# Softmax shares carried in the expert rows, gathers that add, and the last group's rows placed earlier

**Trace summary.** The page is one execution under the profiler, slowest core; times in us unless marked ns, Lnnn a source line. Parts: engine busy times, 40 slices in busy tenths (PEclk is TensorE's granted clock), DMA queues, the critical chain, the costliest instruction groups (busy, mean ns, idle before and its releaser), DMA issues. The chain is left out here.

```text
span 1469.5 us, 27762 instructions
## 1 busy us (share of the span) xinstructions
PE 1248.0 (85%) x7917; PEld 811.4 (55%) x7971; DVE 906.4 (62%) x2890; ACT 712.9 (49%) x1370; POOL 856.9 (58%) x1056
## 2 busy tenths in 40 slices
PE   5999993999999258988988899689999399988876
PEld 2565652777777034555545455346566277666653
DVE  5777763222222479999999997368777434346646
ACT  1111110666666048988988888411111066556550
POOL 1476664444444776777777742136666557777761
PEclk9999997999999579999999999879999799999998
DMA  9993323899898311111111100033233378899985
GB/s 367 394 400 127 110 90 121 254 300 296 284 298 272 107 41 47 37 50 36 41 45 36 43 7 1 21 144 110 92 111 121 110 246 279 263 316 361 355 312 176
DMA packets 111701, 250.54 MB, mean 170 GB/s; under 512 B 23184, under 2 KB 56592, under 8 KB 110224
## 3 DMA queue, kind: packets, MB, share of 16 engines
q0 software_dynamic: 43008, 127.71, 25.3%
q1 hardware_dynamic: 61136, 106.47, 21.4%
q10 hardware_dynamic: 7488, 15.57, 3.2%
HBM read 134.58 MB, written 115.08 MB: 170 GB/s over the span
## 5 line engine op out<-in xcount | busy, mean ns | idle before, releaser
L253 POOL DMA_INDIRECT sorted_x<-r_xn,rows x256 | 257.7, 1007 | 188.3 <-DVE rows L353 102.4
L761 POOL DMA_INDIRECT results<-e_y,e_dest x192 | 187.0, 974 | 78.8 <-issue 46.0
L796 PE MATMUL e_p_u<-up,e_xT 128*128 x1536 | 209.0, 280 | 6.2 <-ACT e_hT L852 4.8
L796 PEld LDWEIGHTS e_p_u<-up,e_xT 128*128 128x128 f32 x1536 | 190.1, 195 | 11.6 <-issue 11.1
L1340 DVE TENSOR_REDUCE a_mx<-a_p_s 128x2 f32<-128x512 f32 x256 | 172.3, 682 | 14.7 <-PE a_p_s L1595 13.0
L788 PE MATMUL e_p_x<-ident,e_xt 128*128 128x128 f32 x768 | 128.9, 292 | 60.6 <-DMA e_xt<-sorted_x 58.1
L859 ACT ACTIVATE e_y<-e_p_y 128x512 f32<-128x512 f32 x192 | 114.7, 597 | 115.2 <-PE e_p_y L811 62.5
L492 ACT ACTIVATE r_hT<-r_p_g 128x512 f32<-128x512 f32 x60 | 35.8, 597 | 274.7 <-PE r_p_u L524 274.7
L1494 ACT ACTIVATE a_prob<-a_p_e 128x512 f32<-128x512 f32 x256 | 148.8, 606 | 8.7 <-PE a_p_e L1606 4.6
L788 PEld LDWEIGHTS e_p_x<-ident,e_xt 128*128 128x128 f32 x768 | 83.3, 144 | 125.8 <-DMA e_xt<-sorted_x 72.4
L841 ACT ACTIVATE e_xT<-e_p_x 128x512 f32<-128x512 f32 x192 | 114.4, 596 | 71.6 <-PE e_p_x L788 60.5
(11 more groups left out here) (209 smaller groups left out, 2316.6 us busy)
## 6 DMA issues: line engine op xcount, KB each, us to landing
sorted_x<-r_scratch SPq DMA_DIRECT2D x48, 528.0 KB, 16.5
e_xt<-sorted_x POOLq DMA_DIRECT2D x96, 264.0 KB, 4.3
e_xt<-sorted_x SPq DMA_DIRECT2D x96, 264.0 KB
e_dn<-in_dn SPq DMA_DIRECT2D x384, 64.0 KB, 3.3
results<-e_y POOLq DMA_DIRECT2D x96, 256.0 KB, 3.6
yk<-results ACTq DMA_DIRECT2D x24, 512.0 KB
up<-in_up SPq DMA_DIRECT2D x2, 4096.0 KB, 20.4
up<-in_up SPq DMA_DIRECT2D x8, 1024.0 KB, 5.1
```

Source lines behind the costliest of these rows:

```text
L253: pool.indirect_dma_start(io.sorted_x[:, :], bass.IndirectOffsetOnAxis(ap=st.rows[:, k, t:t + 1], axis=0), xn[:, t, :], None).then_inc(sca ...
L761: pool.indirect_dma_start(io.results[:, :], bass.IndirectOffsetOnAxis(ap=dest[:, i:i + 1], axis=0), y[p % 4][:, j, :], None).then_inc(y_ou ...
L796: last = nc.tensor.matmul(p_u[b][:, j * P:(j + 1) * P], xT[b][:, j, c, :], st.up[:, ds(at[j] + c * 2 * F, 2 * F)], start=(c == 0), stop=(c ...
```

**Starting point.**

| what | value |
|---|---|
| median of 3 runs | 1477.63 us (1475.01 to 1477.64) |
| profiled execution, its own time | 1471.32 us |
| its span | 1469.5 us |
| busy: PE, DVE, ACT, POOL | 1248.0, 906.4, 712.9, 856.9 us |
| DMA moved | 250.54 MB |

**Task.**

```python
# x: (16, 256, 256) f32; E, F, K = 64, 64, 4; shared hidden 2 * 256; 16 query heads, 8 key heads of 16
def ffn(x):                          # on 4096 tokens
    scores = softmax(x @ router_w)
    idx = top_k(x @ router_w + router_bias, 4)
    w = scores[idx] / scores[idx].sum()          # shares of the four experts
    routed = sum_k w_k * (silu(x @ wg[e_k]) * (x @ wu[e_k])) @ wd[e_k]
    shared = sum_s (silu(x @ swg[s]) * (x @ swu[s])) @ swd[s]
    return routed + shared

x = x + 0.5 * ffn(layernorm(x))
x = x + attention(layernorm(x))      # per batch of 256 tokens: rotary q, k
x = x + 0.5 * ffn(layernorm(x))
```

**Change tried.**

1. In the first layer each group's shares are computed in its own turn (through tanh, so that ScalarE keeps its table) and written into the row's last four columns. The expert stretch picks the row's own share and multiplies it into the gate. The results are then ready to be added.
2. Attention's gathers add into the residual in the DMA (`compute_op=ALU.add`), and `combine` on VectorE is gone. The gathers of three batches are issued inside the expert stretch. Each waits for the one before on the same tile.
3. In attention two operations move from GpSimd to VectorE (`add_turned`, the key copies), and one copy of `qkT` from ScalarE to VectorE.
4. In both routings the last group's rows are placed ahead of its shared expert. In the second layer that shared expert moves from the last stretch into the routing.
5. The second expert stretch adds six groups of results in place of five.

```diff
-EARLY = 5
+EARLY = 6
+AHEAD = 3
@@ route_and_shared, VectorE
+            def shift_group(g):
+                its = chosen[:, :, g * GT:(g + 1) * GT]
+                link(nc.vector.tensor_reduce(best[:, 0:GT], its.rearrange("p k t -> p t k"), AX.X, ALU.max))
+                nc.vector.tensor_tensor(its, its, best[:, 0:GT].unsqueeze(1).broadcast_to([P, K, GT]),
+                                        ALU.subtract).then_inc(routed, 1)
+            def share_group(g):
+                th, tot_g = ex[:, :, g * GT:(g + 1) * GT], tot[:, 0:GT]
+                v.wait_ge(ex_done, g + 1)
+                link(nc.vector.tensor_scalar(under, th, -1.0, 1.0, ALU.mult, ALU.add))
+                link(nc.vector.reciprocal(under, under))
+                link(nc.vector.scalar_tensor_tensor(th, th, 1.0, under, ALU.add, ALU.mult))
+                link(nc.vector.tensor_reduce(tot_g, th.rearrange("p k t -> p t k"), AX.X, ALU.add))
+                link(nc.vector.tensor_scalar(tot_g, tot_g, 2.0, None, ALU.mult))
+                link(nc.vector.reciprocal(tot_g, tot_g))
+                nc.vector.tensor_tensor(xn[:, g * GT:(g + 1) * GT, D + K:XW].rearrange("p t k -> p k t"), th,
+                                        tot_g.unsqueeze(1).broadcast_to([P, K, GT]), ALU.mult).then_inc(shared_out, 1)
@@ route_and_shared, TensorE, first layer
+                g = NG - 1
+                up(g - 1, 3)
+                up(g, 0)
+                count(g)
+                up(g, 1)
+                base(g)
+                down(g - 1, 0)
+                planes(g)
+                down(g - 1, 1)
+                up(g, 2)
+                up(g, 3)
@@ experts, GpSimd
+            def add_early(t, k):
+                g, b = t // GT, t // TB
+                if k == 0:
+                    for q in range(4):
+                        pool.wait_ge(y_out[q], bounds[g] // 8 * 16)
+                wait(pool, st.got_rows[t % (2 * TB)], (b // 2 * K + k) * 16)
+                pool.indirect_dma_start(st.x[:, t * D:(t + 1) * D], None, io.results[0:bounds[g] * P, :],
+                                        bass.IndirectOffsetOnAxis(ap=st.rows[:, k, t:t + 1], axis=0),
+                                        compute_op=ALU.add).then_inc(st.got_rows[t % (2 * TB)], 16)
@@ the loop over pairs
+                    i = (p - bounds[0] // 2 - 4) // 2
+                    if p % 2 == 0 and 0 <= i < AHEAD * TB * K:
+                        add_early(*((i % GT, i // GT) if i < GT * K else (GT + i % TB, (i - GT * K) // TB)))
@@ experts, VectorE, first layer
+                    for j in range(2):
+                        last = nc.vector.scalar_tensor_tensor(h[b][:, j, :], sg[b][:, j, :], share[q][:, j:j + 1],
+                                                              p_u[b][:, j * P + F:(j + 1) * P], ALU.mult, ALU.mult)
+            def shares(s, q):
+                if real(s) and not scatters:
+                    b = q % 2
+                    v.wait_ge(x_in[q], (s - q) * 4 + 16)
+                    nc.vector.tensor_tensor(ours[b], xt[q][:, :, D:D + K], tag of s, ALU.is_equal).then_inc(share_link, 1)
+                    nc.vector.tensor_tensor(ours[b], ours[b], xt[q][:, :, D + K:XW], ALU.mult).then_inc(share_link, 1)
+                    nc.vector.tensor_reduce(share[q][:, :], ours[b][:, :, :], AX.X, ALU.add).then_inc(share_link, 1)
@@ combine_and_store: late group's up, silu, gate, down and add_shared removed
+            for g in (EARLY, last):
+                for h in range(2):
+                    add_results(g, h)
@@ attention, GpSimd
-            def add_turned(p, j):
...
+            def take(b, par, k):
+                if there(b) and b >= AHEAD:
+                    for j in range(TB):
+                        t = TB * b + j
+                        wait(pool, got[TB * par + j], (b // 2 * K + k) * 16)
+                        pool.indirect_dma_start(X[:, t * D:(t + 1) * D], None, io.results[0:NX * P, :],
+                                                bass.IndirectOffsetOnAxis(ap=st.rows[:, k, t:t + 1], axis=0),
+                                                compute_op=ALU.add).then_inc(got[TB * par + j], 16)
             def stage(s, par):
-                take(s + 3, 1 - par, (0, 1, 2))
-                add_turned(s + 1, 0)
+                take(s + 3, 1 - par, 0)
                 first_rest(s + 1, 0)
-                add_turned(s + 1, 1)
-                take(s + 3, 1 - par, (3,))
+                take(s + 3, 1 - par, 1)
                 third_parts(s + 1, 0)
                 first_rest(s + 1, 1)
+                take(s + 3, 1 - par, 2)
                 third_parts(s + 1, 1)
                 root(s + 2)
                 place_v(s + 1, 1 - par)
+                take(s + 3, 1 - par, 3)
@@ attention, VectorE: combine(...) removed at k = 0, 3, 5, 8; turn() now also adds
+                    nc.vector.tensor_tensor(qk[j], turn_c[j], turn_s[j], ALU.add).then_inc(qk_ready, 1)
+            def first_keys(p, j):
+                if there(p):
+                    v.wait_ge(qk_ready, 2 * p + j + 1)
+                    nc.vector.tensor_copy(parts[j][:, NH:NQK, K1, :], qk[j] keys, three times).then_inc(k_part1, 1)
```

More of the change, by code:

```diff
@@ L132, in route_and_shared @@
         best = spare_dn.take(NT)
+        under = spare_dn.take(K * GT).rearrange("p (k t) -> p k t", t=GT)
         tot = spare_dn.take(NT)
@@ L189, in route_and_shared @@
         routed = m.sem(n + "routed")
[L190 to L196, removed]
+        up_done = m.sem(n + "up_done")
+        silu_done = m.sem(n + "silu_done")
+        gated = m.sem(n + "gated")
+        down_done = m.sem(n + "down_done")
+        added = m.sem(n + "added")
         last_group = (0, NG // 2 - 1, NG - 1)
@@ L415, in _ @@
                 v.wait_ge(consts_in, 16 * len(st.consts))
-                nc.vector.tensor_copy(xn[:, :, D + K:XW], st.result_rows[:, :, :])
-                for g in range(NG):
-                    choose(g)
+                choose(0)
+                for g in range(NG - 1):
                     gate(g, 0)
@@ L432, in _ @@
                     gate(g, 2)
+                    share_group(g)
                     take_rows(g)
-                    gate(g, 3)
+                    if g < NG - 2:
+                        gate(g, 3)
                     advance(g)
+                    choose(g + 1)
+                g = NG - 1
+                gate(g - 1, 3)
+                gate(g, 0)
+                open_tiles(g)
+                take_logits(g)
+                shift_group(g)
+                gate(g, 1)
+                share_group(g)
+                place_tiles(g)
+                add_shared(g - 1, 0)
+                take_rows(g)
+                add_shared(g - 1, 1)
+                advance(g)
+                gate(g, 2)
+                gate(g, 3)
             else:
@@ L442, in _ @@
                 place_tiles(0)
-                for g in range(groups):
+                for g in range(NG):
                     if g:
@@ L457, in _ @@
                         add_shared(g - 1, 1)
-                    open_tiles(g + 1)
+                    if g + 1 < NG:
+                        open_tiles(g + 1)
                     gate(g, 2)
[L460 to L466, removed]
+                    if g + 1 < NG:
+                        place_tiles(g + 1)
+                gate(NG - 1, 3)
+            if late:
+                shift_logits()
+            add_shared(NG - 1, 0)
             owners()
-            shares()
-            add_shared(groups - 1, 1)
+            if late:
+                shares()
+            add_shared(NG - 1, 1)
         @block.scalar
@@ L482, in keep_xnT @@
                 act.wait_ge(xnT_done, 2 * g + h + 1)
-                to = late4[:, :, h, :] if late and g == NG - 1 else xnT4[:, g, :, h, :]
-                nc.scalar.activation(to, p_t[h][:, :].rearrange("p (c w) -> p c w", c=KC), ACT.Copy).then_inc(xnT_copied, 1)
+                nc.scalar.activation(xnT4[:, g, :, h, :], p_t[h][:, :].rearrange("p (c w) -> p c w", c=KC), ACT.Copy).then_inc(xnT_copied, 1)
             def keep_logits(g):
@@ L492, in silu, with tangents @@
                 nc.scalar.activation(hT[g % 2][:, c, :], p_g[c % 2][:, :], ACT.Silu).then_inc(silu_done, 1)
+            def tangents(g):
+                act.wait_ge(routed, g + 1)
+                its = slice(g * GT, (g + 1) * GT)
+                nc.scalar.activation(ex[:, :, its], chosen[:, :, its], ACT.Tanh, scale=0.5).then_inc(ex_done, 1)
             def exponentials():
@@ L500, in _ @@
             keep_logits(0)
-            for g in range(groups):
+            for g in range(NG):
                 silu(g, 0)
-                if late:
+                if late and g + 1 < NG:
                     keep_xnT(g + 1, 0)
@@ L506, in _ @@
                     keep_logits(g + 1)
+                if first_layer and g == NG - 1:
+                    tangents(g)
                 silu(g, 1)
+                if first_layer and g < NG - 1:
+                    tangents(g)
```

(90 more changed lines are left out.)

127 lines of the change are left out of this document (47 added, 80 removed).

**After the run.** Run time went down by 2.2%.

The changed kernel takes 1442.86 us (median of 4 runs, 1441.72 to 1446.38) against 1476.79 us for the kernel before: a ratio of 0.9776, 95% interval 0.9756 to 0.9796. The profiled execution of it took 1442.32 us, its span is 1440.5 us.

What follows compares the result with a forecast made beforehand. TensorE and DMA were taken as nearly full in the expert stretches, VectorE as pacing attention. Terms -10 -14 -4 -6 +1 +4 +2 -12 summed to -39 us: 1439 us, 1418 to 1460 in 8 cases of 10.

Steps and rivals of the forecast that it cites:

- Attention's start: Before attention's first flip: three batches gathered earlier leave only clearing and the norm, minus 14 us; minus 4 in filling steps.
- Attention, steady: Attention's batches: VectorE 2 us lighter, but TensorE needs 22.7 us; 0.7 us less per batch, 10 us in all.
- GpSimd gathers cost the same, about 1 us each: Attention's gathers on GpSimd: adding ones were claimed to cost the same as before, about 1 us each.
- The forecast's own danger: Attention: adding gathers landing over 6 us late, four in a row per batch, make GpSimd set the pace: 1490 us.
- First experts: First layer's expert stretch: 24 gathers into a full DMA system, plus 4 us.
- First routing: First routing: GpSimd idles 5.7 us before the last group's rows; planes move ahead of shared work, minus 6 us.
- Second routing and the end: Second routing: one shared expert beside scatters, plus 1 us. End: 16 adds, four gates, last down projections leave, minus 12 us.
- The second experts: Second layer's expert stretch: one more group of results added there, plus 2 us.

**Why the forecast was right in its total, and where its steps were wrong.**

The kernel became 2.2% faster, 1476.79 to 1442.86 us; 1439 us was forecast, in a range of 1418 to 1460. The range held the time, but two steps missed by more than 6 us, one of them with the wrong sign, and one reason was wrong. That the total came within 4 us is in part luck: by the traces the first routing and the first experts came out 19.3 us dearer than forecast and the other steps 9.3 us cheaper, and the medians differ by 33.9 us where the traced spans differ by 29.0.

**The main cause.** The span fell by 29.0 us, and three stretches gave 45.6: attention's steps (445.3 to 428.8 us), once the weighted adds of the results had gone from VectorE into gathers that add, with GpSimd relieved to carry them; attention's start (22.8 to 7.9 us from its first memset to its first flip, TensorE's turning of the rows), by gathering three batches among the experts; and the end (29.6 to 15.4 us), by one group of results and a shared expert less in it. The first experts gave back 10.3 us and the first routing 7.0. Runs show what each rests on. With four VectorE operations put back into each batch, 2.3 us of work, attention grew by 16.4 us, as much as it had won. With no gather in the expert stretch the kernel took 1466.06 us, and attention's first flip came 31.8 us after the memset; attention with its start then took 465.2 us against 468.1 before the change, so little was left of the gain there. With the two GpSimd operations and the ScalarE copy moved back to their old engines it took 1502.71 us, 26 us slower than before the change. So the adding gathers pay here because three batches are fetched early and because the moves were made at the same time; no run parts the two operations taken off GpSimd from the copy taken off ScalarE.

**Attention's start: right, for more than the reason given.** The forecast was that without the gathers only clearing and the norm remain, minus 14 us; it was minus 14.9. It took the plain gathers of before as the alternative. Adding gathers would have been worse: each must wait for the last on its tile to land, 5.5 us from the start of the first to the start of the second and 4.1 us to the third in the run without early ones. The Trainium skill, DMA: Bandwidth & Descriptors, Rules for kernel authors, says that an accumulating DMA reads its destination and writes it later, with nothing to hold the bytes in between, and that one has to wait for the earlier DMA's semaphore. The kernel follows that rule, and the traces show its price; no run here dropped the wait.

**Attention, steady: right size, wrong reason.** The forecast was 0.7 us less per batch because VectorE gets 2 us lighter and TensorE then needs 22.7. Measured: 25.57 to 24.71 us, VectorE 24.1 to 22.7 us busy a batch (its share of 600 to 800 us times the batch), TensorE about 23 in both. VectorE became 1.4 us lighter and not 2: the operations it took over cost 2.6 us, close to the 2.7 foreseen, but four short ones of the softmax, unchanged in the code, took 20.1 us in the 200 in place of 14.2; why, no run shows. With 2.3 us a batch of extra VectorE work the batch grew by 1.64 us (about 1.3 without two batches in which the clock fell), and TensorE's waits for VectorE doubled from 7.6 to 15.8 us in 200. So TensorE had not taken over: VectorE still passes on more than half of each microsecond. By that slope the 1.4 us taken off VectorE are worth 0.8 to 1 us, an estimate, and 0.86 was measured. That fits a gain that came of VectorE, net, and only since GpSimd was kept from becoming the bound. It is not the only change there: before, TensorE's largest wait was for ScalarE's `prob` (8.2 us in the 200), and in the changed kernel that wait is gone, which may be the copy taken off ScalarE.

**"GpSimd gathers cost the same, about 1 us each": wrong.** An adding gather took 1.59 us of GpSimd, 144 DMA packets in place of 48, and the DMA share in attention went from 0.14 to 0.31. With the adding left out and all else kept it was 0.97 us and 0.15. In attention this cost 4.1 us. The forecast's own danger, a gather slow enough to make GpSimd the pace with 1490 us for it, was put down to landing times over 6 us; it needed only the issue time and GpSimd's order, with no wait of GpSimd for a landing from 600 to 800 us, and came true, at 1502.71 us, in the run with the moves undone.

**First experts: plus 4 forecast, plus 10.3 measured.** The mechanism was right (a full DMA system, 24 gathers more: TensorE's waits for loads from 380 to 470 us rose from 1.8 to 8.0 us), the size was not. The early gathers cost 8.0 us, of which 7.2 go with the adding; 24 plain ones would cost 0.8. The remaining 2.3 us had no term in the forecast: with no gathers in it the stretch is 225.7 us against 223.4 before the change. They may be the work on shares that VectorE does there, which no run took out; from 300 to 320 us, before the first gather, TensorE is busy 20.00 us of 20 in spite of it.

**First routing: minus 6 forecast, plus 7.0 measured, the wrong sign.** Two things were missed, and the forecast had no term for either. The shares per group lengthen VectorE's turn, so that TensorE waits in seven groups for the planes (the tables from which VectorE works out the places) to be read, and they stand ahead of the last rows: with the old order and the shares kept the last rows came 6.1 us later than before the change, and the experts' first flip follows the last rows by 29.3 or 29.4 us with and without the change. And the new order takes an up (one block of the shared expert's first products) away from in front of the last group's flip; there TensorE idled 3.91 us and its clock then fell from 2.4 to 1.2 GHz (granted 0.84 on the mean from 190 to 210 us), the logits taking 3.67 us in place of 2.00. That stands against what placing ahead was to give: the old order has the experts' first flip at 261.7 us, the new one at 262.7 and, in two runs, at 261.2 and 260.8. These two, like the run with the old order, kept a granted clock of 1.00 from 90 to 110 us, where the changed kernel had 0.83; with like compared to like, placing ahead gave 0.5 to 0.9 us.

**Second routing and the end: right.** Plus 0.3 us for plus 1: the shared expert that was brought in hides beside the last scatters, as TensorE waits 3.9 us for the first load of sorted rows where it waited 17.3; the same routing took 229.9 to 232.9 us in the other runs, so the size is good to 3 us only. Minus 14.2 us for minus 12: with one group of results put back the end took 21.8 us in place of 15.4, so 6.4 us are the group and 7.8 us, by subtraction, the shared expert gone. The second experts' minus 1.0 us, for plus 2, says nothing, as identical code there took 262.1 to 270.4 us in six kernels.

**What to carry to other kernels.**

A gather that adds in the DMA takes work off VectorE, and puts 0.6 us more on GpSimd, three times the packets on the DMA engines and a landing between any two adds to the same tile; it belongs where those three are free, and it may need its issuing engine relieved in the same edit. Fetch the first tiles of a stretch in the one before, even at a price there: 8.0 us bought 28.5. Before an order is changed to place something early, look at what TensorE has to do while VectorE answers: behind a hole of 3.9 us the flips, the logits and the next block of the shared expert took 3.6 us more at the lower clock, nearly as much again.

**What the runs showed of the hardware that I had not expected.**

- An indirect gather of 128 rows of 1 KB is 48 packets plain and 144 with the add, at DMA shares of 0.14 and 0.31 for the same 42 to 43 GB/s. GpSimd's starts, back to back, lie 1.25 us apart plain (481.28, 482.55, 483.80 before) and 1.85 us with the add. The Trainium skill, Perfetto Trace Analysis, GPSIMD Engine Instruction, advises to time GpSimd by the spacing of starts and not by the reported spans; here both say the same, 0.6 us more.
- The lightest VectorE of all runs, 70% busy, went with the slowest attention, 484.2 us: an engine's relief shows nothing until the strict order of the one that feeds it has been looked at.
- The second expert stretch, with a DMA share of 0.82 to 1.04 in windows of 50 us, varies by 8 us between kernels whose code for it is the same, from 262.1 us at a mean granted clock of 0.98 to 270.4 us at 0.94.
